# Reordering the front, the pair loop's side work and the tail of a two-stage mixture-of-experts kernel

### Which function is being tuned?

```python
# first stage, on patch tokens xp = patches(_ln_c(x)), 4096 x 128
probs = softmax(xp @ router_w); topv, topi = top_k(probs, 2); topv /= sum(topv)
for e in range(8):
    val, g = split(xp @ w1[e])                       # 2 x 256
    out += gate[:, e:e+1] * ((val * sigmoid(g)) @ w2[e])
x = x + unpatch(out)
# second stage, on tokens t = pixels of x, 16 x 1024 x 32
s = softmax(_ln_t(t) @ gate_w.T + gate_b, axis=pixels)
topv, topi = top_k(s over pixels, 8)                 # per image and expert
pooled = sum(topv * _ln_t(t)[topi])                  # per image and expert
o = gelu([pooled, 1] @ weight1) ; o = [o, 1] @ weight2
t[topi] += o * topv
```

### What does the change do?

The calls below are reordered or split; the arithmetic of every value stays. TensorE gets 14 transposes as soon as the identity is made, and 50 in place of 24 before the pair loop. The first batch's slot numbers are computed ahead of half 2. Tables 1 and 2 are made in two parts, in other steps. Half 3's side work begins at step 38 (40 before), half 4's scalings and half 5's first one move into steps 41, 42 and 44, and the square root's table is loaded after the loop. The tail's calls on ScalarE, VectorE and TensorE stand in a new order, and half 7 is added in two parts.

```diff
@@ -41,9 +41,9 @@
 EPS1, EPS2 = 1e-6, 1e-5
 LOWEST = -3e38
 GBUF, OBUF, LAG = 8, 6, 14
-WARM = 24
+WARM_START, WARM_STEPS = 14, 50
 EARLY_HALVES = 4
-STAGE_START = (25, 29, 33, 40)
+STAGE_START = (25, 29, 33, 38)
 
 
 def metaformer_moe_kernel(nc, x, router_w, w1, w2, gate_w, gate_b, weight1, weight2, out):
@@ -181,7 +181,7 @@
         const_step = sem("const_step")
         eps_ready = sem("eps_ready")
         const_ready = sem("const_ready")
-        mixer_ready = sem("mixer_ready")
+        mixer_ready, ident_ready = sem("mixer_ready"), sem("ident_ready")
         x_loaded = [None] + [sem(f"x_loaded{s}") for s in range(1, SETS)]
         x_first_loaded = [sem(f"x_first_loaded{j}") for j in range(2)]
         rw_loaded, w1_loaded, w2_loaded = sem("rw_loaded"), sem("w1_loaded"), sem("w2_loaded")
@@ -438,6 +438,7 @@
             link(nc.gpsimd.memset(ident[:, :], 0.0))
             link(nc.gpsimd.affine_select(out=ident[:, :], in_=ident[:, :], compare_op=ALU.not_equal, fill=1.0,
                                          base=0, pattern=[[-1, P]], channel_multiplier=1))
+            pool.sem_inc(ident_ready, 1)
             rows_of_blocks(block_mean[:, :].rearrange("p (b c) -> p b c", c=CHAN),
                            [[CHAN, SET_IMG], [0, CHAN]], CHAN, 1.0 / CHAN)
             link(nc.gpsimd.tensor_tensor(mixer[:, 0, 0:P], ident[:, :], block_mean[:, :], ALU.subtract))
@@ -617,12 +618,11 @@
                         by_gate(n, p - STAGE_START[n])
                     if p == STAGE_START[n] + 6:
                         squares(n)
-                if p == PAIRS:
-                    load_table(ACT.Sqrt, 5)
-                    by_gate(4, 0)
-                if p == PAIRS + 1:
-                    by_gate(4, 1)
-
+                for i in range(2):
+                    if p == 41 + i:
+                        by_gate(4, i)
+                if p == 44:
+                    by_gate(5, 0)
             n = PAIRS
             part_x(0)
             for p in range(n + 2):
@@ -686,36 +686,34 @@
                         last.then_inc(y_ready[v][j], 1)
 
 
-            def both_gates(n):
-                by_gate(n, 0)
-                by_gate(n, 1)
-
-            squares(3)
-            by_gate(5, 0)
+            load_table(ACT.Sqrt, 5)
             deviations(0, 4)
             by_gate(5, 1)
             squares(4)
-            for n in range(4):
-                copy_rows(n)
+            copy_rows(0)
+            copy_rows(1)
+            deviations(4, 5)
+            copy_rows(2)
+            copy_rows(3)
             squares(5)
-            deviations(4, 6)
+            deviations(5, 6)
+            by_gate(6, 0)
             load_table(ACT.Exp, 4)
             soften(0)
-            load_table(ACT.Sqrt, 6)
+            by_gate(6, 1)
             copy_rows(4)
-            both_gates(6)
             copy_top(0)
             squares(6)
+            load_table(ACT.Sqrt, 6)
             deviations(6, 7)
             copy_rows(5)
             copy_pooled(0)
-            activate(0)
-            load_table(ACT.Sqrt, 1)
             copy_rows(6)
-            copy_out(0)
             squares(7)
             deviations(7, 8)
+            activate(0)
             copy_rows(7)
+            copy_out(0)
             load_table(ACT.Exp, 2)
             soften(1)
             load_table(ACT.Gelu, 3)
@@ -775,7 +773,7 @@
 
                 if n == 0:
                     variance(0)
-                if 1 <= n < HALVES - 1:
+                if 1 <= n < HALVES - 1 and n != 2:
                     variance(n + 1)
                 scaled = scale_half(n)
                 if n == 0:
@@ -823,24 +821,27 @@
                                         ).then_inc(pads_ready, 1)
                 dve.wait_ge(dve_step, steps[0])
                 link(nc.vector.tensor_scalar(need_i[:, 1, u], need_i[:, 0, u], 7, None, ALU.logical_shift_right))
-                nc.vector.tensor_copy(tiles_of[:, u], need_i[:, 1, u]).then_inc(dve_step, 1)
-                steps[0] += 1
-
-            def tile_table(u):
+                link(nc.vector.tensor_copy(tiles_of[:, u], need_i[:, 1, u]))
+
+            def tile_experts(u):
 
                 a, b = UNIT_START[u], UNIT_START[u + 1] if u + 1 < UNITS else TABLE
                 span = slice(a, b)
-                dve.wait_ge(dve_step, steps[0])
                 link(nc.vector.tensor_tensor_scan(end_of[:, u], one_chain[:, :], tiles_of[:, u], 0.0, ALU.mult, ALU.add))
                 link(nc.vector.tensor_scalar(gap_of[:, u], tiles_of[0:1, u], -float(P), float(REGION), ALU.mult, ALU.add))
-                cmp, gap = tile_cmp[:, 0:b - a], tile_gap[:, 0:b - a]
-                wide = [1, b - a, EXP1]
+                cmp, wide = tile_cmp[:, 0:b - a], [1, b - a, EXP1]
                 link(nc.vector.tensor_tensor(cmp, place_row[:, span].unsqueeze(2).to_broadcast(wide),
                                              end_of[0:1, u].unsqueeze(1).to_broadcast(wide), ALU.is_ge))
-                link(nc.vector.tensor_tensor(gap, cmp, gap_of[:, u].unsqueeze(1).to_broadcast(wide), ALU.mult))
                 link(nc.vector.reduce_sum(tile_exp[:, span], cmp, AX.X))
                 link(nc.vector.tensor_scalar(tile_off[:, span], tile_exp[:, span], float(EXP1 - 1), float(UP), ALU.min,
                                              ALU.mult))
+
+            def tile_rows(u):
+
+                a, b = UNIT_START[u], UNIT_START[u + 1] if u + 1 < UNITS else TABLE
+                span = slice(a, b)
+                cmp, gap, wide = tile_cmp[:, 0:b - a], tile_gap[:, 0:b - a], [1, b - a, EXP1]
+                link(nc.vector.tensor_tensor(gap, cmp, gap_of[:, u].unsqueeze(1).to_broadcast(wide), ALU.mult))
                 link(nc.vector.reduce_sum(tile_gaps[:, span], gap, AX.X))
                 nc.vector.tensor_tensor(tile_row[:, span], tile_gaps[:, span], row_start[:, span], ALU.add
                                         ).then_inc(table_ready, 1)
@@ -864,14 +865,16 @@
             link(half(1))
             dve.wait_ge(const_ready, 2)
             top_two(0)
+            variance(3)
+            slots_of(0)
             link(half(2))
-            slots_of(0)
             top_two(1)
             link(half(3))
             slots_of(1)
             unit_counts(0)
             link(half(4))
-            tile_table(0)
+            tile_experts(0)
+            tile_rows(0)
             link(half(5))
             top_two(2)
             link(half(6))
@@ -951,12 +954,11 @@
 
                 link(nc.vector.tensor_tensor(token_rows(n), token_rows(n), outputs(n, 1), ALU.add))
 
-            def add_unscaled(n):
-
-                for i in range(2):
-                    dve.wait_ge(back_loaded[n][i], 16 * 2 * TOPK)
+            def add_unscaled(n, i):
+
+                dve.wait_ge(back_loaded[n][i], 16 * 2 * TOPK)
                 for k in range(TOPK):
-                    for b in range(SET_IMG):
+                    for b in (2 * i, 2 * i + 1):
                         t = n * HALF_TILES + b
                         last = nc.vector.scalar_tensor_tensor(
                             token_rows(n)[:, :, b], outputs(n, k)[:, :, b], gates[:, k, t:t + 1],
@@ -1001,6 +1003,8 @@
                                          (7, variance2)):
                         if p == STAGE_START[n] + after:
                             piece(n)
+                if p == 44:
+                    add_first(4)
 
             dve.wait_ge(const_ready, 3)
             dve.wait_ge(gate_t_ready, 1)
@@ -1015,11 +1019,15 @@
             for p in range(n + 2):
                 if p + 1 < n:
                     part_x(p + 1)
-                if p in (1, 2):
-                    tile_table(p)
-                if p in (4, 5, 6):
-                    back_rows(p - 4)
-                if p == 7:
+                for u in (1, 2):
+                    if p == 3 * u - 1:
+                        tile_experts(u)
+                    if p == 3 * u:
+                        tile_rows(u)
+                for u in range(UNITS):
+                    if p == 8 + 2 * u:
+                        back_rows(u)
+                if p == 14:
                     make_gates()
                 stage_step(p)
                 if p < n:
@@ -1086,30 +1094,30 @@
                     last.then_inc(y_ready[v][j], 1)
 
             dve.wait_ge(small_loaded, 16 * SMALL_LOADS)
-            centre(3)
-            add_first(4)
+            variance2(3)
             add_second(4)
-            variance2(3)
             sum_channels(4)
             centre(4)
             normalise(0, 4)
+            variance2(4)
             add_outputs(5)
-            variance2(4)
+            normalise(4, 5)
             variance2(5)
-            normalise(4, 6)
             score_max(0)
+            normalise(5, 6)
             choose(0)
             add_outputs(6)
+            variance2(6)
+            add_unscaled(7, 0)
+            normalise(6, 7)
             pool_rows(0)
-            variance2(6)
-            normalise(6, 7)
```

(19 more changed lines are left out.)

### What does the profiler show before the change?

One profiled execution on the slowest core, in us unless ns is written; L12 is line 12 of the kernel. 1 busy time (PEld: TensorE's weight loads), 2 busy tenths in 40 slices (PEclk: granted clock), 3 DMA queues, 4 the chain that ended last, 5 costly groups with the idle time before them and its releaser, 6 DMA issues. The chain is left out here.

```text
span 257.0 us, 4953 instructions
## 1 busy us (share of the span) xinstructions
PE 206.4 (80%) x1459; PEld 174.8 (68%) x1459; DVE 181.7 (71%) x426; ACT 144.3 (56%) x326; POOL 136.5 (53%) x179
## 2 busy tenths in 40 slices
PE   2958353758899999999999999999942935899892
PEld 2947242746688999888998889988732425576780
DVE  1599988956999666666667899897739579565422
ACT  4543419414455565655677779758756357456512
POOL 7916777787777777017777400577774774000000
PEclk9995955578999999999999999999975685899999
DMA  6998974444154544335555433454331221000404
GB/s 214 263 210 217 261 209 140 123 118 137 62 155 138 149 137 137 112 90 134 143 139 150 129 91 88 118 140 109 92 92 51 55 52 41 0 4 0 163 3 163
DMA packets 42006, 31.05 MB, mean 121 GB/s; under 512 B 8044, under 2 KB 36732, under 8 KB 41980
## 3 DMA queue, kind: packets, MB, share of 16 engines
q1 hardware_dynamic: 37752, 22.32, 31.5%
q0 software_dynamic: 4096, 8.40, 11.6%
q10 hardware_dynamic: 132, 0.02, 0.0%
HBM read 15.63 MB, written 15.07 MB: 120 GB/s over the span
## 5 line engine op out<-in xcount | busy, mean ns | idle before, releaser
L503 POOL DMA_INDIRECT room<-slot_rows,back_i x64 | 62.2, 972 | 51.1 <-DMA slot_rows<-room 32.5
L489 POOL DMA_INDIRECT slot_x<-xn,slot_i x64 | 63.2, 987 | 25.7 <-issue 18.9
L915 DVE TENSOR_TENSOR room<-bank,room 128x512 f32<-128x512 f32 x43 | 29.6, 689 | 27.7 <-ACT room L583 27.7
L1263 PE MATMUL bank<-w_parts,hs_hi 128*128 x172 | 46.0, 344 | 3.4 <-DVE room L930 3.4
L583 ACT ACTIVATE room<-bank 128x512 f32<-128x512 f32 x43 | 25.6, 595 | 33.9 <-PE bank L1244 33.0
L1265 PE MATMUL bank<-w_parts,hs_lo 128*128 x172 | 38.7, 225 | 0.0
L1242 PE MATMUL bank<-w_hi,xs_hi 128*128 x86 | 38.4, 446 | 0.0
L1263 PEld LDWEIGHTS bank<-w_parts,hs_hi 128*128 128x128 f32 x172 | 33.0, 192 | 4.2 <-issue 4.2
L1243 PE MATMUL bank<-w_lo,xs_hi 128*128 x86 | 34.5, 401 | 0.0
L1244 PE MATMUL bank<-w_hi,xs_lo 128*128 x86 | 34.3, 398 | 0.0
L1265 PEld LDWEIGHTS bank<-w_parts,hs_lo 128*128 128x128 f32 x172 | 33.5, 195 | 0.0
(11 more groups left out here) (181 smaller groups left out, 362.6 us busy)
## 6 DMA issues: line engine op xcount, KB each, us to landing
room<-slot_x SPq DMA_DIRECT2D x86, 64.0 KB, 2.0
slot_rows<-room SPq DMA_DIRECT2D x86, 64.0 KB
room<-in_L_conv_w_dram SPq DMA_DIRECT2D x4, 512.0 KB, 12.2
out_dram<-room SPq DMA_DIRECT2D x8, 256.0 KB, 2.2
xa<-in_x_dram SPq DMA_DIRECT2D x3, 512.0 KB, 5.8
slot_x<-zeros SPq DMA_DIRECT2D x3, 512.0 KB
slot_x<-zeros SPq DMA_DIRECT2D x24, 64.0 KB
slot_x<-xn,slot_i POOLq DMA_INDIRECT x64
```

The source lines that it names most:

```text
L489: nc.gpsimd.indirect_dma_start(slot_x[:, :], bass.IndirectOffsetOnAxis(ap=slot_i[:, k, t:t + 1], axis=0), xn[:, t, :], None).then_inc(x_se ...
L503: nc.gpsimd.indirect_dma_start(back[:, t, k, :], None, slot_rows[UNIT_OF_HALF[n]][:, :], bass.IndirectOffsetOnAxis(ap=back_i[:, k, t:t + 1 ...
L915: nc.vector.tensor_tensor(glu[:, p % 2], up_banks(p)[:, :, 0:HID], sig[:, p % 2], ALU.mult).then_inc(glu_ready, 1)
L1263: mm(down_bank[:, a], h_hi, w2_flat[:, bass.ds(offs[a] + k * 2 * D, 2 * D)], start=(k == 0), stop=False)
```

### How fast was the old version?

| what | value |
|---|---|
| time, median of 3 (range) | 258.51 us (257.89 to 258.8) |
| the profiled execution: its time, its span | 258.67 us, 257.0 us |
| TensorE busy, share of the span | 206.4 us, 80% |
| VectorE, ScalarE, GpSimd busy | 181.7, 144.3, 136.5 us |
| granted TensorE clock, 39 to 51 us, 51 to 58 us, 77 to 180 us | 0.50, 0.74, 1.00 of full speed |
| TensorE busy from 77 to 180 us | 103.00 of 103 us |
| first batch: last mask done, slot numbers begun, first indirect store (start) | 16.46 + 0.22, 18.68, 20.23 us |
| weight splitting by VectorE ends (49.78 + 4.02) | 53.80 us |
| first row tiles transposed (start) | 54.73 us |
| unit 2's gathers, first and last (start) | 195.34, 214.95 us |
| second softmax begins | 235.34 us |

### Faster or slower?

Change in run time: -2.8%.

| kernel | time, median (lowest to highest, runs) | ratio to the kernel before [95% interval] |
|---|---|---|
| before | 258.65 us (257.89 to 260.7, 4) | |
| after | 251.59 us (251.06 to 252.59, 4) | 0.9719 [0.9654, 0.9785] |

The change makes the kernel 2.8% faster. In the profiled executions the span went from 257.0 to 249.4 us, 7.6 us less. From the kernel after, the head of the page: span, busy time of each engine, and the granted TensorE clock in 40 slices, in tenths.

What follows compares the result with a forecast made beforehand. It took the vector engine and GpSimd's scattered stores to hold the front, then TensorE without a gap, then a serial chain after the loop. Savings of 2.5 + 1.5 + 5 - 1.5 = 7.5 us gave 251.0 us, range 247.5 to 255.0.

Steps and rivals of the forecast that it cites:

- the front: Before and in the first pairs: earlier stores, longer warm-up and split tables were to save 2.5 us in all.
- the loop's end: Ahead of the last pair's evacuation: moving the table load and spreading the scalings should return about 1.5 us.
- the tail: After the pair loop: half-by-half adding and late Gelu load save about 5 us, the Exp load gives 1.5 us back.
- Earlier stores: In the front: slot numbers taken first start the stores about 1.2 us sooner, of which perhaps 0.5 us survives.
- this bound: In the front: the vector engine's weight splitting, ending at 53.7 us, holds the first pair despite earlier stores.
- Longer warm-up and split tables: In the front: fifty transposes keep the clock, net near 0.6 us; split tables remove most of 0.93, 0.39, 0.45 us waits.
- The reason given for getting back less than the wait: Loop's end: about 1.5 us of the 2.53 us wait returns, as the fourth half's second scaling waits inside for gathers.
- The fear behind it: Pair loop: earlier scalings wait on gathers, stall it several microseconds, leave TensorE's clock low, ending at 260.5 us; slower 0.07.

### Why was the prediction right in its sum, and where its terms were wrong?

The prediction gave 251.0 us and the kernel took 251.59; its sum was 7.5 us and the span fell by 7.6. The total agrees by luck, because errors cancelled: the front gave 0.9 us more than was said, the loop's end 1.0 us more, and the tail 1.9 us less (1.64 against 3.5).

**The main cause of the measured gain is the front: 3.4 of 7.6 us.** From the first of the transposes that warm TensorE up ahead of the pair loop to the sixth pair, TensorE needs 19.30 us in place of 22.68; in all five traces with the whole new front it is 19.29 to 19.68. With this front alone in the kernel before, the last pair and the first normalised half both came 3.4 us earlier, so it is passed on to the end. In the timed runs that kernel took 256.64 us against 259.03, a ratio of 0.991 [0.9865, 0.9954]: 2.4 us by the medians, with a spread of 3 us among its ten runs. By the medians the step from there to the kernel that also has the new loop code, with the tail's old order, is larger (256.64 to 252.71 us, 3.9 us), so that the front is the largest part rests on the traces.

**Earlier stores: predicted 0.5 us, measured nothing.** The slot numbers were taken ahead of a half that doesn't need them, and the first store began at 18.34 us where it was 20.23, more than the 1.2 us that was said; 0.66 us of it stood already in VectorE's last mask (15.80 us against 16.46). But VectorE's splitting of the weights, which the first pair waits for, ended at 53.77 us against 53.80, and the warm-up began at 47.31 against 47.39. With 24 transposes in the warm-up, as before, and the earlier stores, the rows were asked for 1.50 us sooner (51.11 us against 52.61), but their first transposes began at 54.70 us against 54.73. They followed VectorE's last instruction ahead of them (53.67 + 0.35 = 54.02 us, and 54.06 before) by 0.68 and 0.67 us, so VectorE held the first pair in both kernels. The prediction saw this bound and yet let 0.5 us past it.

**Longer warm-up and split tables: predicted 0.6 us and the rest of 2.5, about 1.4, measured 3.4 together.** The transposes ended at 55.54 us (said: 55.5), the clock stayed at 1.00, and the products came 0.235 us apart, as said. The terms don't add up, though. With 50 warm-ups and the tables whole the front took 22.25 us, 0.43 less than before; with split tables and 24 warm-ups 20.38, 2.30 less; with both 3.38. With the tables whole, the three waits on VectorE grew (1.16, 0.46 and 0.45 us where they were 0.93, 0.39 and 0.45) and took back part of what the clock had gained; only without them does the warm-up bring 1.08 us. And the split tables, with the return rows and gates moved to later steps, bring more than the 1.77 us of the three waits that they remove. Where the other half microsecond comes from stays open. That a wait costs a restart beyond its length isn't shown: in the trace of before, after such a wait the next product follows the four transposes after 0.67 us (64.21 to 64.88) and elsewhere after 0.35 (77.62 to 77.97), but in the kernel after it also follows after 0.67 (65.01 to 65.68) with no wait recorded.

The Trainium skill, "TensorE: Matmul & The Clock Gate", Part 4 (PE-mode transpose), states that work in transpose mode doesn't bring the clock to its full rate. The trace of this case disagrees: from 53 to 55 us only warm-up transposes ran, and the granted clock was 1.00, at 12 transposes per us where there had been 6 from 51 to 52 us at 0.50.

**End of the loop: predicted 1.5 us, measured 2.5.** The wait of TensorE ahead of the last pair's down products fell from 2.53 to 1.10 us, which is the 1.4 us that was meant. With the new front and only the table load moved behind the loop it fell to 1.20 and the loop's last stretch, from the sixth pair on, was 2.1 us shorter; with only the scalings and vector work moved, to 1.15 and 1.8 us shorter; with both, and the tail's old order, also 1.8. What goes beyond the wait in these is mostly the clock under the last pair's products, which was 0.50 while the wait was 2.53 us and stayed at 1.00 for most or all of them behind the shorter one. The term that was missing, put at nothing by the prediction, is the 1.3 us between the loop's last addition and the first normalised half (4.88 to 3.56 us): moving the side work into the loop's steps also took one subtraction and one addition of 0.68 us each out of VectorE's queue there. It appeared whenever the side work was moved, and not when only the load was. Against that, in the kernel after the clock fell under the last pair's products, from 0.36 to 0.52 us each, so that the loop itself gave 1.2 us of those 1.8. The reason given for getting back less than the wait, a scaling that waits inside the loop for its gathers, isn't in this trace: its only such wait, 0.27 us, stands behind the loop. The fear behind it was not empty: in the kernel with 24 warm-ups a scaling waited 0.87 us inside the loop, TensorE then 1.14 us, the clock fell to 0.50, and from the sixth pair to the loop's end it took 122.12 us against 120.84.

The Trainium skill, "ScalarE: Activation LUTs", What ACT_TABLE_LOAD costs, gives about 1.28 us for a load and 1.38 us more for a drain with each switch. The trace agrees with the first (1.28 us) and doesn't show the second: a load from 187.38 begins 0.02 us behind the copy ahead of it, and the next activation follows at 188.68, 0.02 us behind the load's end. The whole detour is 1.4 us up to the next real activation at 188.79, and the measurement decides.

**Tail: predicted 5 - 1.5 us, measured 1.6.** In the profiled execution both terms came out. Beside the same kernel with the old tail order, the new order brings the last score maximum 4.77 us nearer to the first normalised half (32.20 us against 36.97), and the Exp load, now behind the last scores, gives 1.53 us back (3.94 us to the top-eight search against 2.41). The step that failed is the sum of this part: it took the end for unchanged. There the clock fell to 0.50 from 240.3 to 243.7 us; the last six transposes took 0.67 us more from start to start, and from the start of the last eight products to the end of the span it took 0.97 us more. So only 1.35 us of the tail's order were left in the traces, and 1.1 us between the medians: with the old order and everything else the same the kernel took 252.71 us against 251.59. Even that is not sure: from the first normalised half to the end, the three traces with the new order took 58.39, 58.39 and 60.39 us (the last with the tables whole), the old order 59.74.

**What stays open.** Why the clock fell there isn't shown. A fall after 217 us, while TensorE still had products to run, is in all three traces with the new tail order (the kernel after, at 240.3 us; with the tables whole, at 220.5 and 244.4; with 24 warm-ups, at 219.5) and in none of the five with the old one, the kernel before among them. TensorE was recorded as busy for 13.95 of the 14 us before the fall at 240.3 us, so idle time just ahead doesn't explain that one; ahead of the falls at 220.5 and 219.5 us it had stood idle for 1.52 and 1.75 us, until about 2 us before. No run changed that stretch alone.

### What carries over to other kernels?

Two costs in one stretch of the critical path can hide each other: a longer warm-up was worth 0.43 us while short waits on another engine stood behind it, and 1.08 us without them, so price each change with the other's in place. When two pieces of side work stand ahead of one evacuation, moving one may bring nearly all; look for what the second changes elsewhere. A tail that is rearranged should be looked at to its last product: what was won by the order (4.8 us) came out as 1.35 us, after one table load, a longer way to the last products and a clock that fell.

### What did the runs show of the hardware that was not expected?

- The granted clock can halve under a TensorE that is recorded as busy almost without a gap (13.95 of 14 us): 1.00 from 226 to 240 us, 0.50 from 241 to 243, and eight products of 64x512 took 2.94 us where they took 1.99.
- With the 14 transposes at the start the first eight mixing products ran fast in some executions and not in others. In five of seven traces with this same code they took 1.32 or 1.33 us, in two 2.47, as in the kernel before, which has no such transposes. The granted clock reads 1.00 over the first 9 us in the traces of both kinds and in that of the kernel before, so that the clock makes the difference isn't shown.
- The same front code reached the warm-up ahead of the loop between 47.31 and 47.56 us in those five traces and at 48.45 and 49.44 us in those two. That the slow start is the reason isn't shown, since the kernel before, with a slow start too, got there at 47.39. Either way, differences of 1 to 2 us between the spans of single traces say nothing about a change further back; lengths between two instructions of the same trace do.
